# Register-query products in four jobs, an earlier first shift, and a last group normalised by VectorE

## The diff under test

The maxima of the first shift are placed in 13 places of the first pass instead of 16, and that shift two places earlier. In the first A, the wait for the constant rows of KB moves from the end of `leave_mask` to the last group. The register products `rv` become four jobs of 32 products in steps 11 to 14 of B instead of two of 64 in steps 12 and 13. The last denominator job of A moves from step 2 of B to step 4. The load and addition of the second half's residual move from the next A to the end of B, GpSimd scales the second-to-last group of B before A's first sum, and the reciprocal of that group is taken at step 60 of B. The last group of the last batch isn't copied out: VectorE reads its denominators from O, scales it in four pieces, and TensorE adds each piece's products to sums begun in the score banks; each piece is stored by itself. Bookkeeping of the old tail's banks is left out below.

```diff
--- before.py
+++ after.py
@@ -70,9 +70,9 @@
     out[7] = fill_jobs("kt0")
     out[9] = [("va", 0)]
     out[11] = fill_jobs("kt1")
-    for i in range(16):
-        out[15 + i] += ma[2 * i:2 * i + 2]
-    out[31] += [("fa", "a", 0)]
+    for i in range(13):
+        out[15 + i] += ma[(5 * i + 1) // 2:(5 * i + 6) // 2]
+    out[29] += [("fa", "a", 0)]
     return out
 
 
@@ -121,8 +121,8 @@
             s[g * NC + 1][2].append(("fa", "a", 0))
     s[6][2] += [("rs", 0), ("rs", 1)]
     s[10][2] += [("rt", 0), ("rt", 1)]
-    s[12][2] += [("rv", 0)]
-    s[13][2] += [("rv", 1)]
+    for i in range(QB_):
+        s[11 + i][2] += [("rv", i)]
     for c, at in enumerate((45, 47, 53, 55)):
         s[at][2].append(("po", c))
     if more:
@@ -136,7 +136,7 @@
             place(s, g * NC, "b", g + 2)
         elif more:
             place(s, g * NC, "a", g + 2 - GB)
-    s[2][2].insert(0, ("dn", QUADS - 1))
+    s[4][2].insert(0, ("dn", QUADS - 1))
     return s
 
 
...
@@ -340,6 +334,13 @@
 
     def values_of(c):
         return VB[:, c].rearrange("p h (w d) -> p h w d", w=3)[:, :, 0:3:2, :]
+
+
+    tail_rec, tail_val = PTx[:, 0, 0, :], PTx[:, 0, 1, :]
+    upper = small[:, 4:6]
+
+    def tail_bank(c):
+        return Sg[c // 2 % 2][:, c % 2 * HALF:c % 2 * HALF + D]
 
     SR = latT
     PRT = stg[:, 0, :].rearrange("p (c q) -> p c q", c=NC)
@@ -465,6 +466,9 @@
     xr_in = sem("xr_in")
     xr_ready = sem("xr_ready")
     out_done = sem("out_done")
+    tail_ready = sem("tail_ready")
+    tail_full = sem("tail_full")
+    tail_out = sem("tail_out")
 
     N_WQ, N_W = 2 * 16, 15 * 16
     LD_C, LD_A, LD_B, LD_Z = 4 * 16, 3 * 16, 16 * 16, 6 * 16
@@ -687,12 +691,9 @@
                 rows = slice(64 * e + B_MAX_ROWS, 64 * e + 64)
                 src = pick_d[0, 0, :].unsqueeze(0).unsqueeze(1).to_broadcast([64 - B_MAX_ROWS, 2 * QB_, S])
                 sp.dma_start(KB[rows].bitcast(F32), src).then_inc(ones_in, 16)
-            wait_apart(sp, ones_in, 32)
 
         def a_steps(n, b, before):
             for g in range(GA):
-                if before and g == 0:
-                    load_residual(b, 1)
                 if g:
                     dens(n, "a", g - 1)
                 elif before:
@@ -700,6 +701,8 @@
                 kind, nxt = ("a", g + 1) if g + 1 < GA else ("b", 0)
                 if not before and g == 0:
                     leave_extremes()
+                if not before and g == GA - 1:
+                    wait_apart(sp, ones_in, 32)
                 shift(n, kind, nxt, a_spot(n, b, ("fa", kind, nxt)))
                 if before:
                     if g == 0:
@@ -756,8 +759,7 @@
                         store_fill(n, b, f"qk{g - 4}")
                 if g == 7:
                     store_out(b, 0, [b_spot(b, last, ("po", c)) for c in range(4)])
-                    if last:
-                        load_residual(b, 1)
+                    load_residual(b, 1)
                 if g:
                     recs(b, "b", g - 1)
                 else:
@@ -771,10 +773,11 @@
             b_steps(b, False)
             a_steps(b + 1, b, True)
         b_steps(B - 1, True)
-        dens(B - 1, "b", GB - 1)
-        recs(B - 1, "b", GB - 1)
-        store_out(B - 1, 1, [tail_spot(("po", c)) for c in range(4, NC)])
-        wait_apart(sp, out_done, PRIMED + B * 32)
+        for i in range(4):
+            wait_apart(sp, tail_out, i + 1)
+            at = HALF + i * P
+            sp.dma_start(out[B - 1, at:at + P, :], XR[:, i, :]).then_inc(out_done, 16)
+        wait_apart(sp, out_done, PRIMED + B * 32 + 3 * 16)
 
     @block.gpsimd
     def _(pool):
@@ -878,12 +881,12 @@
         def a_steps(n, b, before):
             if before:
                 clear_z(n)
+            if before:
+                scale(b, "b", GB - 2)
             for i in range(QUADS):
                 add(n, i)
-                if before and i == 0:
-                    residual(b, 1)
-                if before and i < 2:
-                    scale(b, "b", GB - 2 + i)
+                if before and i == 1:
+                    scale(b, "b", GB - 1)
                 if i in (4, 6):
                     scale(n, "a", i // 2 - 2)
                 if not before and i in (0, 1, 3, 5):
@@ -908,15 +911,14 @@
                         do_split(n, b, "kt1")
                     if g >= 4:
                         do_split(n, b, f"qk{g - 4}")
+            residual(b, 1)
 
         a_steps(0, None, False)
         for b in range(B - 1):
             b_steps(b, False)
             a_steps(b + 1, b, True)
         b_steps(B - 1, True)
-        residual(B - 1, 1)
         scale(B - 1, "b", GB - 2)
-        scale(B - 1, "b", GB - 1)
 
     @block.scalar
     def _(act):
@@ -1062,7 +1064,6 @@
             b_steps(b, False)
             a_steps(b + 1, b, True)
         b_steps(B - 1, True)
-        take_out(B - 1, "b", GB - 1)
 
     @block.tensor
     def _(pe):
@@ -1200,13 +1201,11 @@
                 for hf in range(2):
                     rt = b_spot(n, last_batch, ("rt", hf))
                     pe.wait_ge(m_free[rt.bank], rt.upto())
-                for q in range(2 * j[1], 2 * j[1] + 2):
-                    for c in range(NC):
-                        for jj in range(4):
-                            h = 4 * q + jj
-                            done = mm(m[32 * jj:32 * jj + 32, 8 * q:8 * q + 8], of_v(c, h),
-                                      PRT[:, c, 8 * h:8 * h + 8], start=(c == 0), stop=(c == NC - 1),
-                                      skip_group_check=True)
+                for c in range(NC):
+                    for jj in range(4):
+                        h = 4 * j[1] + jj
+                        done = mm(m[32 * jj:32 * jj + 32, 0:8], of_v(c, h), PRT[:, c, 8 * h:8 * h + 8],
+                                  start=(c == 0), stop=(c == NC - 1), skip_group_check=True)
             elif kind == "po":
                 if j[1] == 0:
                     pe.wait_ge(reg_fix, n + 1)
@@ -1253,6 +1252,22 @@
                           skip_group_check=True)
             last.then_inc(pv_done, 1)
 
+        def tail():
+
+            pe.wait_ge(o_done, B * GROUPS - 2)
+            for c in range(4, NC):
+                at = c * P
+                for q in range(QA_):
+                    mm(tail_bank(c), OA[:, q, at:at + P], NA[:, q, :], start=(q == 0), stop=False)
+                mm(tail_bank(c), OB[:, 0, at:at + P], Wp[:, 0, :], start=False, stop=False)
+            pe.wait_ge(o_done, B * GROUPS - 1)
+            for c in range(4, NC):
+                mm(tail_bank(c), OB[:, 1, c * P:(c + 1) * P], Wp[:, 1, :], start=False, stop=False)
+            for c in range(4, NC):
+                pe.wait_ge(tail_ready, c - 3)
+                mm(tail_bank(c), tail_val[:, (c - 4) * P:(c - 3) * P], Wp[:, 1, :], start=False, stop=True
+                   ).then_inc(tail_full, 1)
+
         def of_batch(j, n, b):
 
             own = j[0] in ("mb", "dn", "rs", "rt", "rv", "po") or (j[0] == "fa" and j[1] == "b")
@@ -1326,8 +1341,7 @@
             a_steps(b + 1, b, True)
         b_steps(B - 1, True)
         values(B - 1, STEPS_B - 1, "b")
-        for j in TAIL:
-            job(j, tail_spot(j), B - 1, B - 1, True)
+        tail()
 
     @block.vector
     def _(dve):
@@ -1526,25 +1540,48 @@
                 v.tensor_copy(PRT[:, 4 * j[1]:4 * j[1] + 4, :], m[:, :].rearrange("p (c q) -> p c q", c=4)
                               ).then_inc(free, 1)
             elif kind == "rv":
-                i = j[1]
-                mv3 = m[:, 16 * i:16 * i + 16].rearrange("p (w r) -> p w r", w=2)
-                for w in range(2):
-                    own.link(v.stream_shuffle(rt1[:, i, w, :], mv3[:, w, :], [(1 - w) * DB + a % DB for a in range(32)]))
+                i, w = j[1] // 2, j[1] % 2
+                own.link(v.stream_shuffle(rt1[:, i, w, :], m[:, 0:8], [(1 - w) * DB + a % DB for a in range(32)]))
                 own.settle()
-                own.link(v.reciprocal(rt1[:, i], rt1[:, i]))
+                own.link(v.reciprocal(rt1[:, i, w, :], rt1[:, i, w, :]))
                 own.settle()
-                for w in range(2):
-
-                    own.link(v.scalar_tensor_tensor(rt2[:, w, i, :], mv3[:, w, :], halves[:, w:w + 1], rt1[:, i, w, :],
-                                                    ALU.mult, ALU.mult))
-                own.settle()
-                v.tensor_tensor(ORn[:, i, :], rt2[:, 0, i, :], rt2[:, 1, i, :], ALU.add).then_inc(free, 1)
+
+                last = v.scalar_tensor_tensor(rt2[:, w, i, :], m[:, 0:8], halves[:, w:w + 1], rt1[:, i, w, :],
+                                              ALU.mult, ALU.mult)
+                if w:
+                    own.link(last)
+                    own.settle()
+                    even = b_spot(n, n == B - 1, ("rv", j[1] - 1))
+                    wait_apart(dve, m_free[even.bank], even.upto())
+                    last = v.tensor_tensor(ORn[:, i, :], rt2[:, 0, i, :], rt2[:, 1, i, :], ALU.add)
```

(37 more changed lines are left out.)

## The program it belongs to

```python
xn = _layernorm(x, axis=-1)
# A
attn = jax.nn.softmax(jnp.einsum('bhsd,bhtd->bhst', q, k) * scale, axis=-1)
o = jnp.einsum('bhst,bhtd->bhsd', attn, v_c)
out_a = o.transpose(0, 2, 1, 3).reshape(b, s, N_HEADS * D_K) @ W_O + b_O
# B
logits = jnp.einsum('bqhd,bkhd->bhqk', q * scale, k)
x_pos, x_neg = masked_attn(pos), masked_attn(~pos)
reg_out = (x_pos[:, :REG] + x_neg[:, :REG]) * 0.5
tok_out = jnp.where(pos[:, :, None, None], x_pos[:, REG:], x_neg[:, REG:])
out_b = jnp.concatenate([reg_out, tok_out], axis=1).reshape(Bx, Nx, Cx) @ W_proj + b_proj
return x + out_a + out_b
```

## Where the time went without the edit

| | us |
|---|---|
| median of 3 runs (lowest, highest) | 2928.48 (2927.09, 2930.65) |
| profiled execution: its time, its span | 2925.61, 2923.8 |
| TensorE matmul busy, share of span | 2791.4, 95% |
| VectorE busy | 2260.7, 77% |
| ScalarE busy | 1649.1, 56% |
| GpSimd busy | 1376.4, 47% |

### Its profile

The page is one execution under the profiler, slowest core; times in us unless marked ns, Lnnn a source line. Parts: engine busy times, 40 slices in busy tenths (PEclk is TensorE's granted clock), DMA queues, the critical chain, the costliest instruction groups (busy, mean ns, idle before and its releaser), DMA issues.

```text
span 2923.8 us, 45386 instructions
## 1 busy us (share of the span) xinstructions
PE 2791.4 (95%) x16873; PEld 1255.4 (43%) x16873; DVE 2260.7 (77%) x4151; ACT 1649.1 (56%) x1899; POOL 1376.4 (47%) x643
## 2 busy tenths in 40 slices
PE   6888999999999999999999999999999999999997
PEld 4643434443345343453334433453434533344333
DVE  5776887777877888778877788778887788777891
ACT  2444566555655556555665557555665556655674
POOL 6657422692228712395225922278122962259201
PEclk9999999999999999999999999999999999999998
DMA  5524234401352124511344013530244112540001
GB/s 173 188 44 91 70 96 100 87 17 46 101 108 59 33 60 107 114 27 36 88 106 87 18 37 105 103 68 21 64 116 105 36 36 80 115 87 17 22 14 38
DMA packets 129149, 213.45 MB, mean 73 GB/s; under 512 B 47889, under 2 KB 76561, under 8 KB 128753
## 3 DMA queue, kind: packets, MB, share of 16 engines
q1 hardware_dynamic: 125120, 203.21, 29.2%
q10 hardware_dynamic: 3808, 7.34, 0.7%
HBM read 138.31 MB, written 72.50 MB: 72 GB/s over the span
## 4 chain that ended last, share of the span: by engine, by line
PE 66%; DVE 12%; POOL 12%; issue 4%; DMA 3%; ACT 2%; SPq 1%; POOLq 0%; ACTq 0%; DVEq 0%
PE O L1252 20%; PE M L1139 12%; DVE mx L1472 9%; PE M L1133 8%; POOL PTx L848 7%; PE S L1240 6%; PE S L1237 6%; PE M L1167 4%; POOL PT L848 3%; PE M L1217 2%; PE M L1219 2%; PE M L1179 1%; PE M L1185 1%; ACT PT L1002 1%; PE M L1163 1%
## 5 line engine op out<-in xcount | busy, mean ns | idle before, releaser
L1472 DVE TENSOR_REDUCE mx<-M 128x1 f32<-128x512 f32 x3072 | 1949.8, 682 | 374.3 <-PE M L1133 186.0
L1002 ACT ACTIVATE PT<-S 128x1024 f32<-128x1024 f32 x1280 | 1240.1, 1022 | 757.5 <-PE S L1240 480.5
L1139 PE MATMUL M<-KB,QB 50*128 50x512 f32 x2048 | 619.7, 477 | 29.8 <-DVE mx L1472 12.4
L1252 PE MATMUL O<-PT,VB 128*32 128x512 f32 x4096 | 552.3, 611 | 2.3 <-ACT PT L1002 2.3
L1139 PEld LDWEIGHTS M<-KB,QB 50*128 50x128 f32 x2048 | 253.6, 184 | 641.9 <-DVE mx L1472 330.9
L1133 PE MATMUL M<-KA,QA 98*128 98x512 f32 x1024 | 418.6, 458 | 8.0 <-DVE mx L1472 6.5
L1240 PE MATMUL S<-QB,KB 52*128 52x512 f32 x2048 | 377.7, 432 | 8.8 <-ACT PT L1002 7.8
L1002 ACT ACTIVATE PTx<-S 128x1024 f32<-128x1024 f32 x256 | 248.3, 1022 | 194.3 <-PE S L1237 160.7
L1237 PE MATMUL S<-QA,KA 114*128 114x512 f32 x1024 | 318.3, 412 | 15.2 <-DMA QA<-sh_d 15.2
L848 POOL TENSOR_TENSOR PT<-PT,PTx 128x2048 f32<-128x2048 f32 x64 | 293.0, 4578 | 21.3 <-POOL PT L848 10.4
L848 POOL TENSOR_TENSOR PTx<-PTx,PT 128x2048 f32<-128x2048 f32 x64 | 292.1, 4569 | 15.8 <-POOL PTx L848 13.8
(11 more groups left out here) (155 smaller groups left out, 2074.6 us busy)
## 6 DMA issues: line engine op xcount, KB each, us to landing
qk_d<-stg SPq DMA_DIRECT2D x32, 1024.0 KB
KA<-kt_d SPq DMA_DIRECT2D x48, 512.0 KB, 7.3
QB<-qk_d SPq DMA_DIRECT2D x192, 128.0 KB
KB<-qk_d SPq DMA_DIRECT2D x192, 128.0 KB
kt_d<-stg SPq DMA_DIRECT2D x16, 1024.0 KB
RB<-recb_d SPq DMA_DIRECT2D x64, 256.0 KB
PT<-in_x SPq DMA_DIRECT2D x8, 1024.0 KB, 7.1
RB<-rec_d SPq DMA_DIRECT2D x32, 256.0 KB
```

The source lines that it names most:

```text
L1002: nc.scalar.activation(probs(kind, of_a)[:, 2 * pair:2 * pair + 2, :], Sg[pair][:, :].rearrange("p (j s) -> p j s", j=2), ACT.Exp, scale=S ...
L1139: done = mm(m[:, :], QB[rows, 2 * q + a, at:at + P], KB[rows, 2 * q + a, keys], start=True, stop=True)
L1252: last = mm(O[32 * jj:32 * jj + 32, :], lhs, probs(kind, k)[:, jj, :], start=(c == 0), stop=(c == NC - 1), skip_group_check=True)
L1472: v.tensor_reduce(mx[:, g % 2, unit, kh:kh + 1], m[:, :], AX.X, ALU.max).then_inc(free, 1)
```

## Measured

The kernel needs nearly the same time, 0.21% less.

The changed kernel took 2923.87 us (median of 7 runs, 2915.83 to 2926.32), beside 2928.8 us for the kernel before (7 runs): a ratio of 0.9979, 95% interval 0.9969 to 0.9989. That is faster, by a fifth of a per cent, where 29 us had been forecast. The profiled execution of the changed kernel (2926.32 us) is the slowest of its seven, so its span differs by 0.6 us from the span before, where the medians differ by 4.9: what these two traces show as lost is some 5 us more than what the medians lost.

The account below looks back on a forecast made before the run. The prediction took one chain after the last values to bound the end, and PE, 95% busy, to leave little in the loop. Sum: 2928.5 - 15.5 - 11 - 3 = 2899 us, 8 times in 10 between 2886 and 2913.

Parts of the forecast that it names:

- a step of the prediction: In the loop: the residual's addition leaves GpSimd's A stage, where ScalarE waits 76.5 us; part of 3 us saved.
- The end: After the last values: VectorE's four pieces of 1.5 us replace the old chain, other products formed meanwhile; 15.5 us saved.
- The start: First scores wait 15.2 us for shift rows; earlier first shift and moved constant-row wait give 11 us back.
- The loop: Little to gain, PE 95% busy; four smaller register jobs and the residual's addition leaving GpSimd's A stage save 3 us.
- The other side: Residual load waits, GpSimd scales before A's first sums: seven stages lose 5 us each, kernel ends at 2934; slower 0.04.

## Looking back

### Why the prediction was wrong

Forecast were 2899 us, as 15.5 us saved at the end, 11 at the start and 3 in the loop. The measured time was 2923.87 us, 4.9 us less than before.

**Main cause.** The change put two waits in front of urgent work on engines that take their work in order. With both orders mended and all else of the change kept, the kernel took 2905.76 us, 0.9925 of the kernel before where the change had 0.9979: the two waits cost 15.8 us (good to some 9 by the intervals), more than the 10.5 us that the new end brings alone. Mended one by one they gave 7.9 and 7.3 us, each good to some 5.

The first is on GpSimd, and there a step of the prediction failed: it said that the residual's addition leaves GpSimd's A stage, where ScalarE waits 76.5 us in all for its sums, and counted that as part of the 3 us saved in the loop. The addition left that stage by name only: it is now the last instruction of B, right in front of A's first sum, and ScalarE's waits came to 76.6 us. In the last batch GpSimd stood until 4.0 us after the last group of B for the residual's load, added it (2.3 us), cleared Z and scaled, and the first sum started 9.0 us after that group instead of 2.7. A's first group takes 18.3 us more over seven batches, its second 4.7 less.

The second is on SyncE, which now waits longer for A's last denominators; in the first batch the transfers into Z come behind that wait, 10.3 us later, and the first group of B there took 35.6 us instead of 27.5. The prediction put the move of that denominator job (one number in a list of jobs) at nothing, both ways: it also shortened B's first group by 9.5 us over the seven later batches, and with the job put back alone that gain went again (207.9 us for these groups, 205.9 before, 196.4 with the change).

**The end: right, somewhat overrated.** The step said that VectorE's four pieces would be the chain and that the other products hide behind them. The end became 12.5 us shorter in the trace, 10.5 us when it was put alone into the kernel before (2916.94 us), not 15.5. A piece took 0.29 + 0.96 + 0.36 us, close to the 1.5 us forecast. The mis-sized term was TensorE's: the products that were to be done meanwhile ran from 2909.54 to 2916.64, 7.1 us, and VectorE, with two pieces ready, stood 4.23 us for them, since its first addition comes ahead of the other two pieces. They were never counted; the records before give 0.86 us for four records of such a product (two products), so sixteen products are 6.9 us.

**The start: wrong.** The step said that 11 of 15.2 us of waits for the shift rows would come back. The waits did shrink to 5.7 us, and the third group of A in the first batch ended at 290.0 us, at 289.9 before: nothing came back. The first scores started at 157.90 us, at 157.92 before: where TensorE had stood 7.06 us for the shift rows, it now had products of the first pass to do. The first shift left at 154.32 instead of 154.71, and its maxima now displaced VectorE's other work of the first pass: the last cosines' minimum and maximum came at 162.9 instead of 157.8, so TensorE waited for VectorE instead (4.24 us in one place) and the first group ended 3.0 us later. SyncE's wait for the constant rows (10.3 us) went, and its longest wait for the store after them grew from 10.1 to 15.7 us; the third shift left at 244.13, before at 243.63. Six more traces bear it out: the third group ended at 290.0 and 289.0 us in two with the old start, at 288.0 to 290.1 in four with the new one, no more apart than those of one start are. No run took the two changes of the start apart.

**The loop: the sum of 3 us hid gains and losses of up to 18.** The step said that four smaller jobs change little. Alone they made the kernel 4.1 us faster (0.9986, interval 0.9976 to 0.9997): in the second batch each of the two large jobs made TensorE stall, for 1.59 and 1.76 us, and the granted clock around them was 0.78. The group that holds these jobs went from 35.3 us there to 29.4. The prediction read the busy share of the whole span and one wait of weight loads; the stalls stood in the view of the products' own line, as waits for "issue".

**The other side: the right mechanism, held too unlikely.** The strongest way to the other side was named: the residual's load waits, GpSimd scales before its first sums, at 5 us for each of seven stages. It happened, at 2.6 us for each of seven A's first groups, 1.9 us net of the second. It had been left out of the sum.

That the kernel with both orders mended comes near the 2899 us is luck: the start's 11 us are not in it, and the gains from the denominator job and from the four register jobs, which the sum had not counted, stand in their place.

### What to carry to other kernels

On an engine that takes its work in order, ask of every moved instruction what stands behind it: a wait that costs nothing on a half-idle engine costs part of its length, or most of it, when the next instruction feeds the critical engine (sums that started 6.3 us later cost 1.9 us a batch, transfers that started 10.3 us later 7.3). GpSimd was 47% busy, SyncE only issued transfers, and their order still cost half a per cent. And when a tail is rebuilt, count the work of each engine in it, the part that was to be hidden too, and ask what stands behind each wait of the engine that is to be the chain.

### What the runs showed of the hardware

A run of tiny products can outrun TensorE's supply of instructions, as far as these traces tell. In the kernel before 127 records of 128x8 products went by in 1.24 us, then TensorE stood for 1.59 us without a wait that the profile shows, and the next job stood for 1.76 us; the granted clock of the 12 us around was 0.78. Jobs of half the length showed no such stall in any of six traces. In each stalled job a 16 KB packet on the instruction queue started 0.25 to 0.56 us after the job did, and TensorE went on 1.2 to 1.5 us after the packet's end; the two places lie 128 matmuls and 128 weight loads apart. The Trainium skill, on the page "Runtime: NRT & Kernel Launch", section "Instruction fetch mechanics", says that the sequencer streams instructions in blocks of 256 through a queue of its own, and that this is hidden because instructions are issued more slowly than they are fetched. The 256 agree with this trace; in these two places it was not hidden. That TensorE stood for the fetch fits every such row, but no run moved a block against a job to show it.

The same code took 56.4 us in one profile and 63.6 in another for the two groups around the first batch's move from A to B, where loads for B and the denominators' transfers are in flight together. A difference of a few us in such a place, from one trace each, is no finding.
